# Message product at the head of VectorE's step, one-hots by column, six pairs of buffers, another prologue

### What is the reference?

```python
h = x @ W_in2f
Wij = (ssp(f_ij @ W_f1 + b_f1) @ W_f2 + b_f2) * rcut_ij[:, None]   # ssp = softplus - log 2
agg = segment_sum(h[dst] * Wij, src)                               # message of an edge, summed at its src
x = layernorm(x + ssp(agg @ W_o1 + b_o1) @ W_o2 + b_o2)
alpha = segment_softmax(edge_weight, dst)
nb = normalize(segment_sum(alpha[:, None] * x[src], dst))
comb = normalize(0.5 * (x @ W_self + b_self + nb @ W_nb + b_nb))
x = layernorm(x + layernorm(comb) * gamma + beta)
```

### What does the change do?

- In the message loop VectorE does `rows_of` and `product` of step i-4 ahead of `classify` of step i, instead of after the work of the sums. ScalarE copies `hdst` after its three activations instead of before them.
- The one-hots `member` (bfloat16) and `member_src` (float32) are made by one compare with one scalar for each column of 128, instead of one wide compare; `local` becomes float32.
- The late sums have six pairs of message buffers instead of three, and VectorE locates and classifies a pair ahead of adding an earlier one.
- Prologue: the row counts of `dst` stand before and between the bucket counts, the `dst` tables are made during the ranks, the signs have six buffers instead of two, the copies of `edge_attr` are issued by GpSimd, and the parts of `h` are computed in another order.

```diff
-        signs = [sb(f"signs{k}", [P, C1], BF16) for k in range(2)]
+        signs = [sb(f"signs{k}", [P, C1], BF16) for k in range(6)]
...
+            pool.wait_ge(loaded["src"], 32)
+            pool.wait_ge(loaded["rest"], 64)
+            for q in range(PHASES):
+                pool.dma_start(t.filters_by_dst[...], a["edge_attr"][...]).then_inc(t.filters_in[q], 16)
...
             for b in range(NBU):
                 ...
                 v.copy_predicated(pos[:, :], masks[:, b, :].bitcast(U16), ps_r[b % 2][:, 0:C0]).then_inc(rank_ok, 1)
+                if b == 3:
+                    dve.wait_ge(loaded["src"], 32)
+                    high(GROUP0[1], GROUPS)
+                    ...
+                if b == 7:
+                    dst_tables()
...
-    nc.vector.tensor_tensor(z.member[x % 2][:, :, 0:STEP - 1, :], t.ids16[:, None, None, :].to_broadcast(wide),
-                            z.local[x % 3][:, :, 0:STEP - 1, None].to_broadcast(wide), ALU.is_equal).then_inc(z.member_ok, 1)
+    for d in range(2):
+        for c in range(STEP - 1):
+            last = nc.vector.tensor_scalar(z.member[x % 2][:, d, c, :], t.ids16[:, :], z.local[x % z.ring][:, d, c:c + 1], None, ALU.is_equal)
+    last.then_inc(z.member_ok, 1)
...
-        local = [sb(f"local{u}", [P, 2 * STEP], BF16) for u in range(2)]
+        local = [sb(f"local{u}", [P, 2 * STEP]) for u in range(2)]
...
-                v.tensor_tensor(member[b][:, 0:n * STEP, :], t.ids16[:, None, :].to_broadcast(wide), local[b][:, 0:n * STEP, None].to_broadcast(wide),
-                                ALU.is_equal).then_inc(member_ok, n)
+                for k in range(n * STEP):
+                    last = v.tensor_scalar(member[b][:, k, :], t.ids16[:, :], local[b][:, k:k + 1], None, ALU.is_equal)
+                last.then_inc(member_ok, n)
...
-                step(j, u, N, [(0, classify)])
+                step(j, u, N, [(LAG, rows_of), (LAG, product), (0, classify)])
                 for q, b, x in ranking:
                     rank_mask(q, b, x)
                 step(j, u, N, [(LAG - 1, softplus)])
...
-                step(j, u, N, [(LAG, rows_of), (LAG, product)])
...
-                step(m * BODY, u, N, [(3, copy_hdst), (3, magnitude), (3, exponential), (3, logarithm), (1, copies)])
+                step(m * BODY, u, N, [(3, magnitude), (3, exponential), (3, logarithm), (3, copy_hdst), (1, copies)])
...
-        z = Sums(nc, ctx, t, "late")
+        z = Sums(nc, ctx, t, "late", PAIRS)
...
-                    pair_step(k, x, N, (2, add), (0, locate), (0, classify))
+                    pair_step(k, x, N, (0, locate), (0, classify), (2, add))
```

More of the change, by code:

```diff
@@ L251, in prologue @@
         ps_r = [ps_rank, ps_tot[0]]
-        hiT16 = ps_rank[:, :].bitcast(BF16)
+        hiT16 = ps_tot[1][:, :].bitcast(BF16)
+        ps_row = [psH[1][:, :, :].rearrange("p b d -> p (b d)"), psT[1]]
         loaded = {k: sem(f"loaded_{k}") for k in ("x", "dst", "win", "weights", "tables", "src0", "src", "rest")}
@@ L379, in _ @@
             pool.sem_inc(consts, 2)
+            pool.wait_ge(loaded["src"], 32)
+            pool.wait_ge(loaded["rest"], 64)
+            for q in range(PHASES):
+                pool.dma_start(t.filters_by_dst[P * COL0[q]:P * COL0[q + 1], :].rearrange("(p c) f -> p (c f)", p=P),
+                               a["edge_attr"][P * COL0[q]:P * COL0[q + 1], :].rearrange("(p c) f -> p (c f)", p=P)).then_inc(t.filters_in[q], 16)
             pool.wait_ge(flag_ok, 1)
@@ L452, in _, with turned @@
             act.preload_act_table_set(EXP_LN)
-            def quad(q):
+            def turned(q):
                 act.wait_ge(xT_made, q + 1)
@@ L459, in quad, with first @@
                 s.copy(xT[q % 2][:, 0:n * P], psT[q % 2][:, 0:n * P]).then_inc(xT_copied, 1)
+            def first(q):
+                n = min(4, XB - 4 * q)
                 act.wait_ge(h_made, q + 1)
@@ L463, in quad @@
                 s.copy(t.h3[:, 4 * q:4 * q + n, 0, :], h[:, 4 * q:4 * q + n, :]).then_inc(part0_ok, 1)
-                if q >= 1:
-                    second(q - 1)
             def second(q):
@@ L470, in second @@
                 s.copy(t.h3[:, 4 * q:4 * q + n, 1, :], h[:, 4 * q:4 * q + n, :]).then_inc(part1_ok, 1)
-            def copy_filters(q):
-                act.dma_start(t.filters_by_dst[P * COL0[q]:P * COL0[q + 1], :].rearrange("(p c) f -> p (c f)", p=P),
-                              a["edge_attr"][P * COL0[q]:P * COL0[q + 1], :].rearrange("(p c) f -> p (c f)", p=P)).then_inc(t.filters_in[q], 16)
             def sign(b):
-                wait(act, counted1, b - 1)
-                s.activation(signs[b % 2][:, :], phase_cols(t.hi, 1), ACT.Sign, bias=t.thresholds[:, b:b + 1]).then_inc(sign_ok, 1)
+                wait(act, counted1, b - 5)
+                s.activation(signs[b % 6][:, :], phase_cols(t.hi, 1), ACT.Sign, bias=t.thresholds[:, b:b + 1]).then_inc(sign_ok, 1)
             act.wait_ge(consts, 2)
[L481 to L488, removed]
-            b = 0
-            for q in range(3, QUADS):
-                quad(q)
-                while b < (q - 2) * 5:
+            b = 0
+            for q in range(QUADS + 2):
+                if q < QUADS:
+                    turned(q)
+                if 1 <= q <= QUADS:
+                    first(q - 1)
+                if q >= 2:
+                    second(q - 2)
+                if q == 3:
+                    act.wait_ge(hiT_ok, 2)
+                while b < min((q - 2) * 5, NBU + 1):
                     sign(b)
                     b += 1
-            second(QUADS - 1)
             act.wait_ge(ordered, 1)
@@ L544, in count1, with row @@
             def count1(b):
+                if b == 0:
+                    pe.wait_ge(hiT_ok, PHASES)
                 pe.wait_ge(sign_ok, b + 1)
-                count_columns(nc, ps_tot[1][0:ROWS2, 0:C1], t.halves, b, signs[b % 2][:, :], b == 0, b == NBU).then_inc(counted1, 1)
+                count_columns(nc, ps_tot[1][0:ROWS2, 0:C1], t.halves, b, signs[b % 6][:, :], b == 0, b == NBU).then_inc(counted1, 1)
+            def row(k):
+                n = min(4 * P, COLS - k * 4 * P)
+                wait(pe, row_read, k - 1)
+                nc.tensor.matmul(ps_row[k % 2][0:NBLK, 0:n], sel[:, :], dsts[:, k * 4 * P:k * 4 * P + n], start=True, stop=True).then_inc(row_made, 1)
             pe.wait_ge(consts, 2)
@@ L553, in _ @@
             nc.tensor.matmul(ps_small[:, 1, 0:NBU], t.before[:, :], count_d[:, :], start=True, stop=True).then_inc(totals_d, 1)
+            pe.wait_ge(sel_ready, 1)
+            pe.wait_ge(flag_ok, 1)
+            nc.tensor.matmul(ps_small[0:NBLK, 2, 2:3], ge_first[:, :], t.ones[:, 0:1], start=True, stop=True).then_inc(ge_made, 1)
+            row(0)
             turn_hi(0, 0, GROUP0[1])
+            row(1)
+            for b in range(NBU):
+                count(b)
+                if b in (14, 24):
+                    row(b // 10 + 1)
+            pe.wait_ge(start_ready, 1)
+            nc.tensor.matmul(ps_small[:, 2, 64:64 + NBLK], start_col[:, 0:1].to_broadcast([NBLK, P]), t.ident[0:NBLK, 0:NBLK], start=True, stop=True).then_inc(dst_start_made, 1)
+            pe.wait_ge(incl_ok, 1)
+            start_products(nc, t, ps_small[0:ROWS2, 3, 0:1], ps_small[:, 3, 64:64 + NBU + 1], t.incl[0:NBU, C0 - 1:C0]).then_inc(start_made, 1)
+            pe.wait_ge(row_read, 4)
             pe.wait_ge(loaded["x"], 64)
@@ L558, in _ @@
             next_quad(1)
[L559 to L577, removed]
             pe.wait_ge(base_ok, 1)
-            q, n1 = 4, 0
+            q, n1 = 2, 0
             for b in range(NBU):
@@ L582, in _ @@
                 rank_in_tile(nc, t, ps_r[b % 2][:, 0:C0], b, masks[:, b, :], t.base16[:, 0:C0]).then_inc(rank_made, 1)
-                if b % 5 == 4:
+                if b == 4:
+                    for k in range(1, PHASES):
+                        turn_hi(k, GROUP0[k], GROUP0[k + 1])
+                if b % 4 == 3:
                     next_quad(q)
                     q += 1
-                    while n1 < (q - 4) * 5 - 2:
+                    while n1 < min((q - 4) * 5, NBU + 1):
                         count1(n1)
                         n1 += 1
+            while q <= QUADS:
+                next_quad(q)
+                q += 1
             pe.wait_ge(rank_ok, NBU)
@@ L640, in _ @@
                 v.tensor_scalar(place, flat2(w_r), -1.0, None, ALU.add).then_inc(placed, 1)
+                dve.wait_ge(ordered, 1)
             v.memset(t.dve_junk[:, 0:1], 0.0).then_inc(counts_d, 1)
@@ L647, in high, with row_count @@
                 v.tensor_copy(flat(hi_r), to).then_inc(hi_ready, 1)
-            hi_int = next_i
-            dve.wait_ge(ordered, 1)
+            hi_int = dst_i
+            def row_count(k):
+                n = min(4 * P, COLS - k * 4 * P)
+                dve.wait_ge(row_made, k + 1)
+                wait(dve, row_read, k)
```

(76 more changed lines are left out.)

### Where does the old version spend its time?

The page is one execution under the profiler, slowest core; times in us unless marked ns, Lnnn a source line. Parts: engine busy times, 40 slices in busy tenths (PEclk is TensorE's granted clock), DMA queues, the critical chain, the costliest instruction groups (busy, mean ns, idle before and its releaser), DMA issues. The chain is left out here.

```text
span 5240.9 us, 123343 instructions
## 1 busy us (share of the span) xinstructions
PE 3956.4 (75%) x31104; PEld 3503.1 (67%) x31105; DVE 3260.4 (62%) x11126; ACT 2417.3 (46%) x5836; POOL 3452.9 (66%) x3490
## 2 busy tenths in 40 slices
PE   5787888888688888888677777777777777777772
PEld 3576667777577777777566666666666666666662
DVE  3576767776466666666465666666656666666657
ACT  3676766666466666666434332222222222222221
POOL 1477777777777777777500277777777777777771
PEclk7898989999899999999899788888888888888875
DMA  6123235443344444444465122222222222222252
GB/s 202 34 60 69 60 81 132 124 127 72 95 123 123 123 124 122 122 123 123 110 199 170 44 55 54 54 54 54 54 54 54 54 54 54 54 54 54 54 48 33
DMA packets 715179, 452.95 MB, mean 86 GB/s; under 512 B 546214, under 2 KB 579145, under 8 KB 714780
## 3 DMA queue, kind: packets, MB, share of 16 engines
q1 hardware_dynamic: 605404, 210.14, 18.5%
q0 software_dynamic: 109312, 224.96, 15.6%
q10 hardware_dynamic: 352, 16.55, 0.9%
HBM read 326.90 MB, written 140.88 MB: 89 GB/s over the span
## 5 line engine op out<-in xcount | busy, mean ns | idle before, releaser
L1363 POOL DMA_INDIRECT messages<-msg,place x1708 | 1784.4, 1045 | 639.4 <-issue 478.5
L1653 POOL DMA_INDIRECT xg<-x_nodes,source x1708 | 1618.4, 948 | 530.6 <-issue 515.5
L1744 PE MATMUL ps_l<-xg,ewT 128*128 128x129 f32 x3416 | 595.1, 327 | 573.3 <-DMA xg<-x_nodes,source 546.2
L1786 ACT COPY ewT<-ps_ewT 128x512 f32<-128x512 f32 x427 | 250.3, 586 | 1532.5 <-PE ps_ewT L1734 1523.6
L1744 PEld LDWEIGHTS ps_l<-xg,ewT 128*128 128x128 f32 x3416 | 498.5, 224 | 675.8 <-issue 675.7
L1725 PE MATMUL ps_w<-ident,meta_l 128*128 128x128 f32 x3416 | 761.6, 351 | 8.8 <-DVE other L1681 8.8
L1725 PEld LDWEIGHTS ps_w<-ident,meta_l 128*128 128x128 f32 x3416 | 671.6, 244 | 48.8 <-DVE other L1681 9.2
L1075 DVE SCALAR_TENSOR_TENSOR soft<-ps_pre,soft 128x512 f32<-128x512 f32 x427 | 295.1, 691 | 610.2 <-ACT soft L1334 593.0
L1688 DVE TENSOR_REDUCE top<-ps_w 128x2 f32<-128x512 f32 x427 | 294.3, 689 | 418.6 <-PE ps_w L1726 414.4
L1226 PE MATMUL ps_filter<-weights,soft 128*128 128x128 f32 x3416 | 508.9, 293 | 0.0
L1705 DVE SCALAR_TENSOR_TENSOR sums<-sums,shrink,ps_l 128x129 f32 x854 | 298.1, 349 | 335.3 <-PE ps_l L1744 241.2
(11 more groups left out here) (319 smaller groups left out, 7034.3 us busy)
## 6 DMA issues: line engine op xcount, KB each, us to landing
msg_in_early<-messages SPq DMA_DIRECT2D x420, 258.0 KB
msg_in_late<-messages SPq DMA_DIRECT2D x192, 258.0 KB, 2.8
messages<-msg,place POOLq DMA_INDIRECT x1708
xg<-x_nodes,source POOLq DMA_INDIRECT x1708
f_ones<-filters_by_dst SPq DMA_DIRECT2D x854, 20.0 KB
meta_ring<-meta_by_dst SPq DMA_DIRECT2D x854, 4.0 KB
meta_l<-meta_by_dst SPq DMA_DIRECT2D x854, 4.0 KB
filters_by_dst<-in_edge_attr ACTq DMA_DIRECT2D x1, 4640.0 KB, 45.3
```

What stands on the lines that cost most here:

```text
L1363: pool.indirect_dma_start(t.messages, bass.IndirectOffsetOnAxis(ap=place[:, u, k:k + 1], axis=0), msg[:, u, k, :], None).then_inc(scattere ...
L1653: pool.indirect_dma_start(xg[u][:, k, 0:D], None, t.x1_dram, bass.IndirectOffsetOnAxis(ap=source[u][:, k:k + 1], axis=0)).then_inc(gathere ...
L1744: last = nc.tensor.matmul(ps_sum[b][:, at:at + MSG], share[b][:, k, :], xg[u][:, k, :], start=(k % K == 0), stop=(k % K == K - 1))
```

### How long did it take before?

| what | us |
|---|---|
| median of three runs (5249.88 to 5266.84) | 5259.03 |
| the profiled execution's own time, and its span | 5242.78, 5240.9 |
| busy in the span: PE, DVE, ACT, POOL | 3956.4, 3260.4, 2417.3, 3452.9 |
| first scatter begins (GpSimd idle 41.33 before it) | 205.23 |
| busy in 175 to 190: PE, DVE, ACT, POOL | 1.80, 2.48, 2.58, 0.00 |
| busy in 2000 to 2500: PE, DVE, ACT, POOL | 415.26, 324.17, 329.44, 364.92 |
| busy in 2700 to 2760: PE, DVE, ACT, POOL | 46.02, 38.72, 25.58, 0.00 |
| granted TensorE clock in 1500 to 2500, and in 3500 to 5100 | 1.00, 0.82 |

### Faster or slower?

Faster: a run takes 1.3% less time than it did.

The changed kernel takes 5185.17 us (median of 4 runs, 5177.98 to 5189.59) against 5254.45 for the kernel before on the same chip (median of 4 too): ratio 0.9873, 95% interval 0.9853 to 0.9892. That is 1.3% faster, a third of the forecast gain, and outside the forecast range of 4965 to 5160 us. The profiled executions have spans of 5240.9 and 5181.4 us.

| stretch | before, us | after, us | difference |
|---|---|---|---|
| to the first scatter (prologue and filling) | 205.2 | 141.2 | -64.0 |
| first to last scatter (message loop) | 2381.6 | 2411.3 | +29.7 |
| last scatter to output network (late sums) | 279.1 | 238.1 | -41.0 |
| output network up to the first gather | 106.3 | 110.6 | +4.3 |
| attention and second layer | 2268.7 | 2280.2 | +11.5 |

The account below looks back on a forecast made before the run. The prediction took GpSimd's 1708 scatters at 1.26 us, 2152 us, as the floor of the 2383 us message loop. Terms 100 + 70 + 40 + 25 = 235 us, rounded down to 215 for overlaps, gave 5045 us, range 4965 to 5160.

Parts of the forecast that it names:

- The product at the head frees ScalarE, so some 100 us of waiting go: Message loop: ScalarE proceeds while VectorE makes the sums' one-hots, removing most of GpSimd's waiting for the product; some 100 us.
- Narrow one-hots leave the scatters alone, and 70 us of that reach the end: Message loop: one-hots by column no longer lengthen scatters; 80 ns each, up to 137 us over 1708, of which 70 counted.
- The columns cost about as much as before in bfloat16: VectorE's one-hots: eight bfloat16 columns stay at about 1.23 us; six float32 ones may cost more, but VectorE has slack.
- Late sums give 40 us: Late sums: six buffers and the new order return 40 us of the 70 us that TensorE idles there.
- The prologue gives 25 us: Prologue: the longer ring of signs and earlier tables save about 25 us.
- The rival that I named, VectorE and TensorE in alternation at the second filter: Message loop: product waits for second filter, narrow compares lengthen every step by 0.2 us; 5340 us; slower given 0.07.

### Why the gain was a third of the forecast

**The main cause.** The message loop did not get faster because two moves, each good alone, together close a ring of waits, in which every engine waits for the one before it. The change puts VectorE's product at the head of its step, where it waits for TensorE's second filter before VectorE locates the next pair; and it puts ScalarE's copy of `hdst` behind the three activations, so that TensorE's gather, which has one PSUM buffer, waits for the activations. The ring is: locate, ScalarE's last one-hots, activations, copy, gather, sums, second filter, product, classification, softplus, locate: 12.34 us for two steps in the changed kernel's timeline. With ScalarE's copy put back ahead of the activations and nothing else, the kernel took 4968.7 us and the loop 2190.6 us instead of 2411.3. With the product put back at the tail and nothing else, 5054.6 us and 2276.7. With both put back, 5187.6 us and 2411.8. So from the kernel with both orders of before (and the change's other edits), the product's move alone takes off 219 us and the copy's alone 133, and both together take off 2, which is within the spread of the runs (each kernel's four runs lie within 12 to 20 us). That all of the ring's links hold at once is read from the timeline; that it needs both moves, and the late copy in particular, is shown by these runs and by the copy placed second, behind one activation: 4979.8 us, with the gather's wait down from 73.1 to 5.3 us in 1500 to 2300 us. A second buffer for the gather, which would cut the same link, was not tried.

**The clock fell too, and is a small part of the price.** In 1500 to 2300 us TensorE's granted clock was 0.94 in the changed kernel, with 5.25 us of busy time a step of 512 edges; with the copy first it was 1.00, with 4.87. The steps took 5.97 and 5.11 us. But not all of TensorE's busy time lies on the ring. Here are two pieces of the changed kernel of eight steps each (32 scatters) that ran at full granted clock:

```profile
core 0: us, PE busy (x) PEld busy (x) DVE busy (x) ACT busy (x) POOL busy (x), PEclk, DMA share, GB/s
1837.29:1883.83 46.54, 39.80 (x370) 35.49 (x371) 32.57 (x144) 29.94 (x72) 31.18 (x32) 1.00 0.51 124
2111.54:2159.13 47.59, 40.51 (x377) 36.23 (x377) 33.65 (x149) 29.94 (x72) 31.25 (x32) 1.00 0.47 119
```

They took 5.82 and 5.95 us a step, and the 12.34 us of the ring in the timeline, 6.17 a step, passed at 1.00 as well. So the ring makes the step long at full clock too: of the 0.86 us between the kernels, the lower clock accounts for some 0.02 to 0.15, an estimate from these two pieces. With both orders of before the loop was as long as in the changed kernel at a clock of 0.99. How the rows look where the clock is low, from the timeline of the changed kernel:

```profile
1818.80 1.02 PE L1233 MATMUL ps_hdst<-h,memberT 128*128 x12 [1.29 <-issue]
...
1820.30 0.60 PE L1241 MATMUL ps_filter<-b_rows,ones 3*128 3x512 bf16 x1 [0.48 <-issue]
...
1820.82 2.07 PE L1244 MATMUL ps_filter<-weights,soft 128*128 128x128 f32 x8
```

After waits of 1.29 and 0.48 us the same eight filter matmuls take 2.07 us instead of 1.16; the granted clock from 1820.8 to 1824 is 0.50, against 1.00 from 1806 to 1812: the lower of the two levels, 1.2 instead of 2.4 GHz. A wait of 0.98 us before the gather of 1806.60 had been followed by no such fall (the clock stayed at 1.00 to 1812), and what brings it about was not tried.

**Step by step.**

- "The product at the head frees ScalarE, so some 100 us of waiting go": this is the step that failed. GpSimd's waiting for the product rose by 110 us (160.9 to 270.8). The argument took VectorE's move by itself and never followed what the diff does to ScalarE's order: the copy of `hdst` now stood behind the activations, TensorE's gather waited for it, and the second filter and so the product came late. With the copy put back ahead of the activations the step holds, and its 100 us were too small: GpSimd's wait was 69.0 us there, against 325.5 with both old orders beside the change's other edits.
- "Narrow one-hots leave the scatters alone, and 70 us of that reach the end": the mechanism is right. The mean scatter fell from 1045 to 974 ns, and with wide compares in the changed kernel it was 1041. In the measured kernel nothing of it reached the end: with both new orders, wide and narrow compares gave 5181 and 5185 us. With ScalarE's copy first, where scatters and their issue fill the loop, it was worth 78 us of loop (2190.6 against 2268.8 with wide compares). That the mean goes down agrees with the Trainium skill, "GPSIMD Engine Reference", section "Key points", which has GpSimd share its SBUF interfaces with VectorE and contend with VectorE instructions that have two SBUF inputs; it names two-port modes as well, and by the runs the one-input compares of 128 columns stretched no scatter beyond 1171 ns.
- "The columns cost about as much as before in bfloat16": wrong in size, 1.58 us for eight against 1.23, and 1.32 for six in float32 against 0.96. With both orders of before, where by the order of the code they lie between two products, the loop was 30 us longer than before the change; that the compares alone did this is not shown. The Trainium skill, "VectorE: DVE Perf Modes", section on the TRN2 errata, says that operations reading SBUF pay a fixed cost for each instruction, so that many small tiles pay it often; the traces agree: 197 ns for 128 columns, where the wide compare took 1225 for 1024.
- "Late sums give 40 us": 41.0 measured, though as the balance of two things (279.1 to 238.1). With wide compares the same stage took 217.8 us, so buffers and order gave 61 and the columns took back 20.
- "The prologue gives 25 us": 64.0 measured. The term was under-sized. What each of its parts brought was not tried. The signs' matmuls ran from 76.2 to 165.4 us before and from 55.5 to 104.2 after, and their mean went from 532 to 408 ns.
- The rival that I named, VectorE and TensorE in alternation at the second filter, does exist (242.2 us of VectorE's wait in 1500 to 2500, none before). I priced it through narrow compares at 0.2 us a step and gave it little chance; with wide compares the wait was there as much (262.1 us) and the kernel no faster, and with ScalarE's copy first the kernel took 4968.7 us. Its real partner was the late copy.

### What carries over to other kernels?

When a change reorders two engines at once, draw the whole ring of waits for the new orders, with the lags in steps, and divide its length by the steps it spans; do it for each move alone and for both. There was no one right place for the copy that empties the single PSUM buffer: ahead of the activations it was 216 us better than behind them with the product at the head, and 133 us worse with the product at the tail, where ScalarE stood still at it until the product was done. And run moves of different engines apart: here the better kernel, by 216 us, was the change with one copy left in its old place.

### What did the runs show of the hardware that was not expected?

- GpSimd's indirect transfers became 5 ns longer in every kernel with the change's buffers: the median of attention's gathers is 947 ns before and 952 in all seven others, in code that was not touched, and that of the scatters is 962 before and 967 in the others. Over 1708 gathers that is 8.5 us of the 11.5 that the last stretch grew. The cause stays open; it follows neither the orders nor the compares' form.
- The output network, also untouched, took between 106.3 us and 130.0 from first matmul to attention's first gather. In two windows of 95 us from its start the granted clock was 0.75 in the kernel before and 0.61 in the kernel with the copy first, whose network took 127.9 us. So TensorE's clock in one stage, in one profiled execution of each, differs with the kernel around it; what decides it was not tried.
